# Fifteen zero matmuls in layer 1's first steps of a two-layer attention and mixture-of-experts kernel

## The edit

Fifteen matmuls of zeros are added to TensorE's program: five between the query projection 1 and the transposes of hidden piece 2, and in step 3, the loop's first, three ahead of the first transposes of probabilities and seven ahead of the transposes of keys. They write with start and stop unset into the bank B_A, in which the output of attention and experts is being accumulated, so they add zero to it. They wait for nothing.

```diff
+            def keep_warm(n):
+                for _ in range(n):
+                    zero(B_A, False, False)
+
             def first_rows():
...
             queries1(1)
+            keep_warm(5)
             hidden_transposes(1, 2)
             scores1(0)
...
                 if s - 1 in GATES[1] and not early:
                     hidden_transposes(1, GATES[1].index(s - 1))
+                if s == FIRST1:
+                    keep_warm(3)
                 if 0 <= s - 3 < G1:
                     probs_transposes1(s - 3, 0)
...
                 if 0 <= s - 4 < G1 and s < STEPS1 - 1:
                     out1(s - 4)
+                if s == FIRST1:
+                    keep_warm(7)
                 if s < 2 * CC:
                     (key_transposes if s % 2 else keys_values1)(s // 2)
```

## The computation

```python
x = L0_attn_x                                  # [4, 256, 256]
xn = layernorm(x)
s = attention0(xn)                             # 16 heads of 128, causal
g = silu(moe0(xn))                             # 8 experts (top 2) and a shared one, hidden 176 each
x = x + s * g
xn = layernorm(x)
s = attention1(xn)                             # 32 heads of 64, 8 kv heads, rope, sinks, window 128, causal
g = silu(moe1(xn))                             # 16 experts (top 6) and a shared one, hidden 176 each, biases
x = x + s * g

# one expert of moe1, for every token, weighted by c (0 where it is not chosen)
h = silu(xf @ W1.T + B1) * (xf @ W3.T + B3)
y = y + c[:, None] * (h @ W2.T + B2)
```

## Baseline

| what | us |
|---|---|
| time before, median of 3 (lowest, highest) | 246.03 (244.96, 246.58) |
| profiled execution, its own time | 245.09 |
| its span, slowest core | 243.3 |
| TensorE matmul busy | 222.2 (91%) |
| VectorE busy | 154.4 (63%) |
| ScalarE busy | 150.2 (62%) |
| GpSimd busy | 108.7 (45%) |

### One profiled run, no edit

One profiled execution on the slowest core, in us unless ns is written; L12 is line 12 of the kernel. 1 busy time (PEld: TensorE's weight loads), 2 busy tenths in 40 slices (PEclk: granted clock), 3 DMA queues, 4 the chain that ended last, 5 costly groups with the idle time before them and its releaser, 6 DMA issues. The chain is left out here.

```text
span 243.3 us, 4706 instructions; the slowest of 8 cores (236.3 to 243.3 us)
## 1 busy us (share of the span) xinstructions
PE 222.2 (91%) x1547; PEld 200.3 (82%) x1547; DVE 154.4 (63%) x443; ACT 150.2 (62%) x372; POOL 108.7 (45%) x156
## 2 busy tenths in 40 slices
PE   7479997999999999999988969968999999999793
PEld 2179876999999999989977958856999989998791
DVE  0482436887748655647767898979259786757153
ACT  2359458896875777986762565287356955874521
POOL 3250338287199209668046644031904957450000
PEclk9979999999999999999999999995589999999899
DMA  4929951919984881560099425230440552000000
GB/s 84 305 95 246 282 228 28 263 48 218 289 265 128 235 300 47 148 181 27 10 273 294 152 84 185 68 116 3 127 143 12 175 170 62 19 3 0 0 3 22
DMA packets 9169, 32.46 MB, mean 133 GB/s; under 512 B 1576, under 2 KB 2233, under 8 KB 9146
## 3 DMA queue, kind: packets, MB, share of 16 engines
q1 hardware_dynamic: 9146, 32.16, 44.7%
HBM read 31.98 MB, written 0.13 MB: 132 GB/s over the span
## 5 line engine op out<-in xcount | busy, mean ns | idle before, releaser
L456 POOL TENSOR_TENSOR gu_lo<-gu_raw,gu_hi 128x352 fp32r<-128x352 f32 x28 | 27.5, 1001 | 25.1 <-ACT gu_hi L981 25.1
L456 POOL TENSOR_TENSOR a_lo<-a_raw,a_hi 128x256 fp32r<-128x256 f32 x38 | 28.1, 766 | 22.9 <-ACT a_hi L981 22.9
L456 POOL TENSOR_TENSOR d_lo<-d_raw,d_hi 128x256 fp32r<-128x256 f32 x30 | 21.4, 741 | 10.1 <-ACT d_hi L981 10.1
L532 PE MATMUL ps<-gu_hi,xt_hi 128*128 128x352 f32 x76 | 25.4, 334 | 0.4 <-DVE gu_lo L1238 0.4
L981 ACT ACTIVATE a_hi<-a_raw 128x512 fp32r<-128x512 f32 (+1 forms) x28 | 19.1, 696 | 10.4 <-DMA a_raw<-in_q 6.1
L534 PE MATMUL ps<-gu_hi,xt_lo 128*128 128x352 f32 x76 | 24.9, 327 | 0.0
L533 PE MATMUL ps<-gu_lo,xt_hi 128*128 128x352 f32 x76 | 24.8, 326 | 0.0
L981 ACT ACTIVATE gu_hi<-gu_raw 128x704 fp32r<-128x704 f32 x28 | 21.6, 795 | 0.0
L1444 DVE CUSTOM_DVE_ANT_0 ps<-ps,masks 128x128 f32<-128x128 f32 (+1 forms) x32 | 10.9, 382 | 14.6 <-PE ps L683 14.6
L1364 DVE SCALAR_TENSOR_TENSOR sil<-th,ps 128x352 f32<-128x352 f32 x19 | 9.8, 517 | 13.9 <-ACT th L1000 13.7
L1000 ACT ACTIVATE th<-ps 128x352 f32<-128x352 f32 x19 | 8.9, 467 | 15.5 <-PE ps L534 15.5
(11 more groups left out here) (180 smaller groups left out, 726.9 us busy)
## 6 DMA issues: line engine op xcount, KB each, us to landing
gu_raw<-in_gu SPq DMA_DIRECT2D x14, 704.0 KB, 6.0
a_raw<-in_att SPq DMA_DIRECT2D x12, 768.0 KB, 7.0
d_raw<-in_d SPq DMA_DIRECT2D x14, 384.0 KB, 4.9
w_out<-in_att SPq DMA_DIRECT2D x4, 512.0 KB, 5.7
a_raw<-in_q SPq DMA_DIRECT2D x3, 512.0 KB, 7.4
bqkv<-in_bqkv SPq DMA_DIRECT2D x3, 512.0 KB
xs<-in_x SPq DMA_DIRECT2D x2, 256.0 KB, 5.5
a_raw<-in_q SPq DMA_DIRECT2D x2, 256.0 KB, 6.0
```

What stands on the lines that cost most here:

```text
L456: last = nc.gpsimd.tensor_tensor(lo[:, c], raw[:, c], hi[:, c].bitcast(F32), ALU.subtract)
L532: nc.tensor.matmul(dst, l_hi, r_hi, start=start, stop=False)
```

## Timing with the edit

The kernel now needs 1.4% less time.

The changed kernel takes 242.41 us against 245.5 us before (each the median of four executions, one more for the kernel before than in the table of its times): ratio 0.9863, 95% interval 0.982 to 0.9905. That is 1.4% less. One of the four, 268.52 us, had all four cores of one die at a mean clock of 0.81 to 0.86 and is left out of the ratio; the others took 242.19 to 242.60 us, and one more 241.99.

What follows compares the result with a forecast made beforehand. The slowest core, delayed by its halved clock, was taken to bound the kernel: 237.1 us plus 0.7 for the five, about 238, plus 1.2 for other drops, 239 of span; with 1.8 beyond the span, 241.0 us, range 237.8 to 246.3.

Steps and rivals of the forecast that it cites:

- The cause: Between two busy TensorE stretches: six cores' halved clock, 6.2 us between cores 5 and 6, gone from most cores with zeros.
- The three and the seven are free: Waits for probabilities (1.2 us) and queries (1.6 us): zeros of 0.7 and 1.5 us fit in and should cost nothing.
- The cost of the five: Ahead of the hidden transposes, no TensorE gap: 1.1 us of zeros, part regained from the later wait, cost 0.7 us.
- The allowance for other drops: Core 5 drops again near 228 us, and one of eight cores will often drop somewhere: 1.2 us added to the span.
- The other side: Some core's clock drops anyway; the seven take 3.1 us against a 0.7 us wait: about 249 us; slower by over 1%: 0.09.

## Review

### Why the prediction was right, and where it was not

The forecast was 241.0 us, in a range of 237.8 to 246.3, with 0.74 on faster by over 1%. It measured 242.41 us, 1.4% faster.

**The cause: right.** The forecast said that six of eight cores lose half their clock in step 3, the first step of layer 1's loop, where TensorE waits for the hidden tile (0.9 us), the first probabilities (1.2 us) and the turned queries (1.6 us); that the cores' end times differ for that reason; and that with zero matmuls there, most of them in the waits, most cores would keep it. The main cause of the gain is this: before, six of eight profiled cores fell to 1.2 GHz (granted clock 0.50) in step 3, five of them for 10.5 to 14.5 us through most of which TensorE worked without a pause at half speed; with the change none fell, and the slowest core's stretch from the last norm transposes of layer 1 to the end went from 103.9 to 98.7 us. Of the 103.9 us, 5.0 are step 3's drop (a core with that drop alone needed 102.6, cores with none 97.6) and 1.3 a second, short one near 229 us; both are gone, and 1.1 us is added by the five. With five zeros alone, outside the waits, all eight fell and the kernel took 247.67 us. With ten zeros in the waits but 64 columns wide instead of 512 three fell and it took 244.56; with the same ten at full width none fell and it took 241.24. Over 30 executions of the kernel before, 169 of 240 cores have a mean clock of 0.963 or less, which goes with a long drop; over 16 executions of kernels that have the seven at full width, none of 128 has. Why these waits cost one core its clock and leave another's isn't shown.

**Which zeros do it: finer than forecast.** The seven in the wait for the turned queries are the ones that matter: alone they gave 241.94 us. The three in the wait for the probabilities gave 244.80 alone. With the three no profiled core fell 24 to 26 us past the last norm transposes, where four did before; with the seven none fell later or stayed down. With the seven alone two cores had fallen ahead of them and both were back after 4 us, while before three of the four that fell there stayed down for 14 us. That the seven brought them back isn't shown: with the five alone, five of six such cores came back as quickly, and three of these fell again.

**The three and the seven are free: right.** With the three and seven but without the five, the two cores that never fell needed 97.6 and 97.7 us from the last norm transposes to the end, the 97.6 of such a core before. In the changed kernel, on core 6, which kept its clock in both, the wait for the queries went from 1.6 us to nothing and the key transposes, counted from those norm transposes, came 1.1 us later, no more than the five account for (167.18 - 139.48 = 27.70 us before, 168.08 - 139.25 = 28.83 us after). The zeros cost what was expected: the rows of seven and of three take 1.67 and 0.81 us, so one more is (1.67 - 0.81) / 4 = 0.215 us. The Trainium skill (TensorE: Matmul & The Clock Gate, Part 2, Back-to-back issue gap) has about 216 ns for the isolated gap of a matmul of 512 columns at full clock; the trace agrees.

**The cost of the five: mis-sized, and only half of its story.** I put the five zeros that stand ahead of the waits at 0.7 us of their 1.1, supposing that the later wait for the hidden tile would give some back. That wait shrank by 0.1 us only (0.91 to 0.80), and the stretch from the last norm transposes to the end went from 97.6 to 98.7 us on a core with no drop: 1.1 us, all of it. What I did not see is that the five also spare something. With the three and the seven but without the five, six of eight cores lost the clock for about 4 us near the end, at 1.2 us each; with all fifteen none of 16 did. That nearly cancels: 241.24 us without the five, 241.56 with them, each 1.7% under the kernel before on its chip. The executions that were not profiled agree: taken with the profiled ones, 16 of 32 cores without the five have a mean clock of 0.976 or less, and 3 of 64 with all fifteen. The drop is not the lack of the five alone. It stands behind a wait of 1.3 us that every kernel has, and it becomes common only with the seven at full width and no five (six and seven of eight cores). Without the wide seven, none of the 11 profiled cores that kept their clock in step 3 fell there (two before, four with the three alone, five with the narrow zeros). Why adding the seven brings this drop and the shift of 1.1 us spares it isn't shown by a run.

**The allowance for other drops: too small, and for another reason.** I added 1.2 us for a drop near 228 us as on core 5 before. It was absent in the changed kernel. Instead the slowest core was set by the start of the kernel: it reached those norm transposes at 141.73 us, the quickest at 138.74, and both needed 98.7 us from there. Core 0, the slowest, had the clock at 0.50 from about 11 to 21 us; core 5, the quickest, only for 4 us. Before, this spread was 1.9 us (138.65 to 140.59), and the drop of step 3, 5.0 us on the cores that stayed down longest, decided which core was last. The span came out at 240.4 us where the forecast had 239. Counted from core 6 before (237.1), the five took 1.05 us where I had 0.7, and the slowest core's later start took 2.25 (141.73 - 139.48) where I had allowed 1.2 for other drops: 240.4. Both terms missed to the same side, so no errors cancel. The 1.8 us between span and time held (242.19 - 240.4); 239 and 1.8 make 240.8, which I gave as 241.0. I also had the halved clock of core 5 end at about 176 us; it lasted until about 178.

**The other side.** The way to 249 us supposed that a core falls in spite of the zeros and runs the seven at half speed, 3.1 us in all. In the changed kernel no core fell in step 3. With the seven alone two cores did fall ahead of them, and from the last norm transposes on they took only 1.4 us more than cores that had not, 100.3 against 98.9: the clock came back while the seven ran, and on core 5 they took 1.77 us.

### What to carry to other kernels

Where TensorE's clock falls at the start of a stretch in which TensorE is never idle, the price is not in the waits (here 0.9, 1.2 and 1.6 us) but in the 10 to 14 us after them at half speed. Filler matmuls that fit into the waits cost nothing here. The seven of 512 columns, a row of 1.67 us in a wait of 1.6, kept all profiled cores from a long drop; with the narrow ones, seven of 64 columns in 0.37 us, two of eight still had one. Put them where the trace shows a wait: the five outside one cost their full 1.1 us, and got it back only by sparing a later drop. Then read the later stretches again: with the seven but without the five, a drop near the end came on six or seven cores of eight. On eight cores look at each core's clock, since the time is that of the slowest: with the three alone four of eight cores kept it in step 3 instead of two, and the gain was 0.4%.

### What the runs showed of the hardware beyond that

Cores that run the same program with the same waits to 0.1 us differ in whether they lose the clock (before: cores 5 and 6, waits of 0.9 and 1.2 us on both, one at 0.50 from 164 us, the other at 1.00 throughout). Work ahead of a thin stretch that only moves it by 1.1 us can change this for all cores at once: near 224 us six of eight fell with the three and seven but without the five, none of 16 with all fifteen.

A core that fell did not come back as soon as TensorE was busy again: before, core 5 had no idle time from 168 us on and stayed at 0.50 until about 178 us. With the seven zeros in the stretch both fallen cores were back after 4 us, but so were some without them (one of four before, five of six with the five alone).
